# New orders of issue on four engines, and fewer clock-keeping products, in a four-layer graph network

## What was changed

The calls of the lists of TensorE, VectorE, ScalarE and GpSimd are put in another order for the whole program. The calls that compute are the same ones. The clock-keeping products stand in other places and numbers: 13, 14, 24, 4, 3, 17, 4, 2, 23, 23 before (127), and 13, 3, 6, 7, 2, 3, 7, 3, 11, 10 after (65). `keep_clock_up` takes a condition to wait for. Some waits for a free bank name another semaphore.

```diff
-            def keep_clock_up(n, unused):
+            def keep_clock_up(n, unused, before=None):
+                bank_free(before)
                 for _ in range(n):
                     nc.tensor.matmul(unused[:, 0:P], ident[:, :], ident[:, :], start=True, stop=True)
...
             keep_clock_up(13, ps["L1"])
+            keep_clock_up(3, ps["L1"])
             open_layer("L0", 0)
             project("L0", 0, None)
-            keep_clock_up(14, ps["L1"])
+            keep_clock_up(6, ps["L1"])
             pieces_transposed("L0", 0)
+            scores_0(0)
             open_layer("L0", 1)
-            scores_0(0)
             project("L0", 1, None)
-            keep_clock_up(24, ps["L1"])
+            keep_clock_up(7, ps["L1"])
             mix_0(0)
             pieces_transposed("L0", 1)
-            keep_clock_up(4, ps["L1"])
             scores_0(1)
...
             mix("L1", 1, xn["L1"])
-            keep_clock_up(17, ps_mix)
+            keep_clock_up(7, ps_mix)
             prob_transposed("L2", 0)
...
             hidden_candidate(3, 2, (hidden_done[1], 3))
-            mix_0(7)
-            scores_1(6)
+            new_state_transposed(3, 1, (ag_lo_done[3], 2))
             hidden_reset(3, 2, (r_done[1], 3))
-            new_state_transposed(3, 1, (ag_lo_done[3], 2))
             reset_products(3, 2)
+            han_projection(7)
             prob_transposed("L2", 4)
...
             update_products(2, 15, (z_done[3], 14))
-            keep_clock_up(23, ps["L0"])
+            keep_clock_up(11, ps["L0"], (layer_done["L0"], 15))
             new_state_transposed(2, 15, (ag_lo_done[2], 15))
             neighbour_sum(3, 15, (new_hN[2], 15))
             hidden_candidate(3, 15, (hidden_done[2], 15))
             hidden_reset(3, 15, (r_done[2], 15))
-            new_state_transposed(3, 14, (ag_lo_done[3], 15))
             reset_products(3, 15)
             candidate_products(3, 15, (pre_n_done[2], 15))
             update_products(3, 15, (z_done[2], 15))
-            keep_clock_up(23, ps["L0"])
+            new_state_transposed(3, 14, (ag_lo_done[3], 15))
+            keep_clock_up(10, ps["L0"])
             new_state_transposed(3, 15, (y_done, 14))
```

The lists of the other three engines change in the same manner, for example on GpSimd:

```diff
-            residual_and_bias(7)
-            rsqrt("L3", 3)
-            rsqrt("L1", 6)
-            score_pieces_0(7)
-            open_lo(3)
-            gru_diff(2, 2)
-            attention_mask("L2", 4)
+            rsqrt("L3", 3)
+            score_pieces_0(7)
+            attention_mask("L2", 4)
+            open_lo(3)
+            rsqrt("L1", 6)
+            gru_diff(2, 2)
             gru_diff(3, 1)
```

More of the change, by code:

```diff
@@ L514, in _ @@
             rsqrt("L1", 2)
-            rsqrt("L0", 4)
[L516 to L519, removed]
-            attention_mask("L1", 3)
[L521 to L525, removed]
+            attention_mask("L0", 4)
+            attention_mask("L1", 2)
+            attention_mask("L2", 1)
+            rsqrt("L3", 0)
+            rsqrt("L2", 1)
+            rsqrt("L0", 4)
+            rsqrt("L1", 3)
+            score_pieces_0(4)
+            open_lo(0)
+            residual_and_bias(4)
+            score_pieces_2(1)
+            attention_mask("L0", 5)
+            attention_mask("L1", 3)
+            rsqrt("L2", 2)
             gru_diff(1, 0)
-            attention_mask("L0", 5)
+            attention_mask("L2", 2)
             rsqrt("L0", 5)
             new_lo(1, 0)
-            rsqrt("L2", 2)
             rsqrt("L3", 1)
             score_pieces_0(5)
-            attention_mask("L2", 2)
             rsqrt("L1", 4)
+            attention_mask("L1", 4)
             open_lo(1)
             gru_diff(2, 0)
+            residual_and_bias(5)
             score_pieces_2(2)
-            attention_mask("L1", 4)
-            attention_mask("L0", 6)
+            rsqrt("L0", 6)
             new_lo(2, 0)
             gru_diff(1, 1)
-            rsqrt("L0", 6)
-            residual_and_bias(5)
+            rsqrt("L2", 3)
+            attention_mask("L0", 6)
+            residual_and_bias(6)
             new_lo(1, 1)
+            rsqrt("L1", 5)
             rsqrt("L3", 2)
-            residual_and_bias(6)
-            rsqrt("L2", 3)
+            score_pieces_0(6)
             gru_diff(3, 0)
-            rsqrt("L1", 5)
             open_lo(2)
-            score_pieces_0(6)
+            attention_mask("L2", 3)
+            gru_diff(2, 1)
+            score_pieces_2(3)
             attention_mask("L1", 5)
-            gru_diff(2, 1)
-            attention_mask("L2", 3)
-            score_pieces_2(3)
             new_lo(2, 1)
-            attention_mask("L0", 7)
             gru_diff(1, 2)
@@ L575, in _ @@
+            score_pieces_0(7)
[3 more added lines that the diff above has]
+            gru_diff(2, 2)
+            gru_diff(3, 1)
+            score_pieces_2(4)
+            attention_mask("L0", 8)
+            new_lo(2, 2)
+            attention_mask("L2", 5)
+            gru_diff(1, 3)
+            residual_and_bias(7)
+            rsqrt("L2", 5)
             rsqrt("L0", 8)
-            rsqrt("L2", 5)
-            attention_mask("L1", 7)
             new_lo(1, 3)
+            rsqrt("L3", 4)
@@ L579, in _ @@
+            score_pieces_0(8)
+            rsqrt("L1", 7)
             gru_diff(3, 2)
[L580 to L583, removed]
             open_lo(4)
             gru_diff(2, 3)
-            attention_mask("L2", 5)
             score_pieces_2(5)
+            attention_mask("L1", 7)
+            rsqrt("L0", 9)
             new_lo(2, 3)
+            gru_diff(1, 4)
+            residual_and_bias(8)
+            attention_mask("L1", 8)
@@ L614, in _ @@
[L614 to L619, removed]
+            rsqrt("L3", 6)
+            score_pieces_0(10)
+            rsqrt("L1", 9)
+            residual_and_bias(10)
+            open_lo(6)
+            gru_diff(3, 4)
+            gru_diff(2, 5)
+            score_pieces_2(7)
+            attention_mask("L1", 9)
             new_lo(2, 5)
+            rsqrt("L2", 8)
@@ L1029, in _ @@
-            add_hidden_bias(1, 1)
-            reset_gate(1, 1)
             relation_transposed(4)
+            elu_negative(5)
+            new_hi(2, 0)
+            elu_exp(5)
+            sum_hi(3, 0)
+            candidate(1, 1)
             relu_part("L2", 2)
-            new_hi(2, 0)
-            elu_negative(5)
+            relu_part("L1", 4)
+            update_gate(1, 1)
             exponentials("L2", 2)
-            candidate(1, 1)
-            elu_exp(5)
-            new_nodes(2, 0)
@@ L1039, in _ @@
-            update_gate(1, 1)
-            relu_part("L1", 4)
+            add_hidden_bias(3, 0)
+            new_hi(1, 1)
+            reset_gate(3, 0)
             copy_prob("L2", 2)
-            add_hidden_bias(3, 0)
-            sum_hi(3, 0)
-            new_hi(1, 1)
+            new_nodes(1, 1)
             exponentials("L1", 4)
-            new_nodes(1, 1)
-            reset_gate(3, 0)
+            sum_hi(2, 1)
+            relu_transposed("L0", 6)
+            candidate(3, 0)
             copy_prob("L1", 4)
-            candidate(3, 0)
@@ L1050, in _ @@
-            sum_hi(2, 1)
+            copy_values_0(6)
+            edges_in_place(2)
             open_nodes(2)
-            relu_transposed("L0", 6)
+            update_gate(3, 0)
+            add_hidden_bias(2, 1)
             open_state(2)
+            copy_pieces("L0", 6)
             open_state_hi(2)
-            copy_values_0(6)
-            update_gate(3, 0)
             reset_gate(2, 1)
-            add_hidden_bias(2, 1)
             sum_hi(1, 2)
+            relu_transposed("L2", 3)
+            relu_part("L0", 6)
@@ L1091, in _ @@
             copy_prob("L1", 5)
+            edges_in_place(3)
+            copy_values_0(7)
             update_gate(3, 1)
[L1093 to L1094 removed]
+            open_nodes(3)
             add_hidden_bias(2, 2)
[L1096 removed]
             reset_gate(2, 2)
@@ L1188, in _ @@
+            update_gate(2, 4)
+            candidate(2, 4)
+            relu_part("L0", 9)
+            relu_transposed("L2", 6)
+            sum_hi(1, 5)
             layer_1_input(8)
-            add_hidden_bias(1, 5)
             copy_values(6)
             exponentials("L0", 9)
+            add_hidden_bias(1, 5)
+            new_hi(2, 4)
+            new_nodes(2, 4)
+            copy_pieces("L2", 6)
             reset_gate(1, 5)
-            new_hi(2, 4)
-            copy_pieces("L2", 6)
-            new_nodes(2, 4)
@@ L1196, in _ @@
             relation_transposed(8)
+            update_gate(1, 5)
+            elu_negative(9)
+            sum_hi(3, 4)
+            relu_part("L2", 6)
+            elu_exp(9)
             candidate(1, 5)
-            relu_part("L2", 6)
-            update_gate(1, 5)
-            sum_hi(3, 4)
-            elu_negative(9)
             exponentials("L2", 6)
-            elu_exp(9)
-            add_hidden_bias(3, 4)
+            relu_part("L1", 8)
             reset_gate(3, 4)
             copy_prob("L2", 6)
```

(210 more changed lines are left out.)

1150 lines of the change are left out of this document (558 added, 592 removed).

## What the kernel has to compute

```python
h = relu(layernorm(x)); x = x + L0(h, adj)   # attention, softmax over the other axis, ELU, projection
h = relu(layernorm(x)); x = x + L1(h, adj)   # relation attention, 5 relations, cos time encoding
h = relu(layernorm(x)); x = x + L2(h, adj)   # graph attention
h = relu(layernorm(x)); x = x + L3(h, adj)   # 3 steps: message, neighbour sum, GRU cell
...
# L3, per step
m = einsum('bnd,de->bne', h, weight[i]); aggr = einsum('bst,bsd->btd', A, m)
r = sigmoid(i_r + h_r); z = sigmoid(i_z + h_z); n = tanh(i_n + r * h_n)
h = (1 - z) * n + z * h
```

## Where the time went without the edit

| | |
|---|---|
| time, median of 3 (lowest to highest) | 512.14 us (512.10 to 512.21) |
| span of the profiled execution | 510.0 us |
| TensorE busy | 485.9 us (95%) |
| ScalarE, VectorE, GpSimd busy | 424.5, 416.8, 362.4 us |
| share of the chain that ended last: TensorE, ScalarE, GpSimd, VectorE, issue | 74%, 9%, 8%, 5%, 4% |
| granted clock of TensorE | 0.91 from 20 to 60 us, otherwise 1.00 |

### Its profile

One profiled execution on the slowest core, in us unless ns is written; L12 is line 12 of the kernel. 1 busy time (PEld: TensorE's weight loads), 2 busy tenths in 40 slices (PEclk: granted clock), 3 DMA queues, 4 the chain that ended last, 5 costly groups with the idle time before them and its releaser, 6 DMA issues.

```text
span 510.0 us, 10677 instructions
## 1 busy us (share of the span) xinstructions
PE 485.9 (95%) x3365; PEld 421.4 (83%) x3384; DVE 416.8 (82%) x1291; ACT 424.5 (83%) x1022; POOL 362.4 (71%) x446
## 2 busy tenths in 40 slices
PE   7968898999999999999999999999999999999997
PEld 7957786888788989889888988898988887777786
DVE  4877589888989989898989898988979978777643
ACT  2877879997999899998989899989999798778641
POOL 6846586778887969797878788796977655464520
PEclk9988999999999999999999999999999999999999
DMA  6990000000000000000000000000000000000001
GB/s 178 265 291 12 2 1 3 0 2 1 2 22 1 24 1 22 1 23 1 22 2 3 21 1 22 2 22 1 23 1 23 1 22 1 21 2 21 22 1 41
DMA packets 20638, 14.40 MB, mean 28 GB/s; under 512 B 2657, under 2 KB 17761, under 8 KB 20577
## 3 DMA queue, kind: packets, MB, share of 16 engines
q1 hardware_dynamic: 19728, 13.41, 9.6%
q10 hardware_dynamic: 848, 0.23, 0.2%
HBM read 9.44 MB, written 4.19 MB: 27 GB/s over the span
## 4 chain that ended last, share of the span: by engine, by line
PE 74%; ACT 9%; POOL 8%; DVE 5%; issue 4%; DVEq 0%; POOLq 0%; ACTq 0%
PE ps_side L2616 7%; PE ps_row L2477 5%; PE ps_z L2622 4%; PE ps_z L2623 4%; PE ps_z L2624 4%; PE ps_side L2477 3%; PE ps_side L2622 3%; PE ps_row L2502 3%; PE ps_side L2623 3%; PE ps_side L2624 3%; PE ps_row L2591 3%; PE ps_L L2584 3%; PE ps_L L2483 3%; PE ps_L L2539 3%; PE ps_row L2601 3%
## 5 line engine op out<-in xcount | busy, mean ns | idle before, releaser
L425 POOL TENSOR_TENSOR diff<-hTf,gate_r 128x512 f32<-128x512 f32 x48 | 67.3, 1402 | 22.7 <-ACT gate_r L892 21.2
L792 ACT ACTIVATE prob_L<-prob_L,negm_L 128x128 f32<-128x128 f32 x188 | 73.2, 401 | 2.0 <-DVE negm_L L1674 1.9
L409 POOL TENSOR_TENSOR rstd_L<-veps_L,minus_half 128x4 f32<-128x4 f32 x63 | 69.4, 1101 | 5.2
L1629 DVE SCALAR_TENSOR_TENSOR xn_L<-x_sb,stats_L,rstd_L 128x128 f32<-128x128 f32 x192 | 55.3, 352 | 17.6 <-PE ps_L L2584 11.1
L430 POOL TENSOR_TENSOR hT_lo<-hTf,hT_hi 128x512 fp32r<-128x512 f32 x32 | 41.3, 1291 | 31.8 <-ACT hT_hi L898 31.7
L2616 PE MATMUL ps_side<-adj_sb,hN 128*128 128x128 f32 x384 | 51.4, 277 | 0.8 <-ACT hN L904 0.8
L2616 PEld LDWEIGHTS ps_side<-adj_sb,hN 128*128 128x128 f32 x384 | 47.9, 191 | 2.4 <-ACT hN L904 1.0
L1617 DVE BATCH_NORM_STATS2 stats_L<-x_sb 128x6 f32<-128x256 f32 x126 | 46.3, 421 | 1.7 <-DMA x_sb<-in_x_dram 1.1
L454 POOL TENSOR_SCALAR mask_L<-adj_sb 128x512 bf16<-128x512 int32 x31 | 47.4, 1529 | 0.0
L436 POOL TENSOR_TENSOR hT_lo<-hTf,hT_hi 128x512 fp32r<-128x512 f32 x16 | 20.7, 1295 | 35.4 <-ACT hT_hi L859 35.4
L1731 DVE SCALAR_TENSOR_TENSOR gate_r<-gate_r,hidden_n 128x512 f32<-128x512 f32 x48 | 33.0, 688 | 11.4 <-ACT gate_r L881 11.2
(11 more groups left out here) (234 smaller groups left out, 1611.1 us busy)
## 6 DMA issues: line engine op xcount, KB each, us to landing
out_dram<-x_sb SPq DMA_DIRECT2D x16, 256.0 KB, 2.3
x_sb<-in_x_dram SPq DMA_DIRECT2D x1, 768.0 KB, 7.6
adj_sb<-in_adj_dram SPq DMA_DIRECT2D x1, 768.0 KB, 6.2
x_sb<-in_x_dram SPq DMA_DIRECT2D x2, 256.0 KB, 4.3
adj_sb<-in_adj_dram SPq DMA_DIRECT2D x2, 256.0 KB, 4.7
w_ih_sb<-in_L_gnn_w_ih_dram SPq DMA_DIRECT2D x1, 192.0 KB, 4.5
w_hh_sb<-in_L_gnn_w_hh_dram SPq DMA_DIRECT2D x1, 192.0 KB, 4.4
w_l_sb<-in_L_gnn_weight_dram SPq DMA_DIRECT2D x1, 192.0 KB, 3.7
```

What stands on the lines that cost most here:

```text
L409: nc.gpsimd.tensor_tensor(rstd[u][:, :], veps[u][:, :], minus_half[:, :], ALU.pow).then_inc(rstd_done[s], 1)
L425: nc.gpsimd.tensor_tensor(diff[k][:, :], hTf[k][:, :], gate_r[k][:, :], ALU.subtract).then_inc(diff_done[k], 1)
L792: last = nc.scalar.activation(part(prob[u], b), part(prob[u], b), ACT.Exp, bias=negm[u][:, b:b + 1], scale=-1.0, accum_out=psum_row[u][:, ...
L1629: last = nc.vector.scalar_tensor_tensor(part(xn[s], b), graph(x_sb, g, b), stats[s][:, b, 1:2], rstd[s][:, b:b + 1].to_broadcast([P, D]), ...
```

## Timing with the edit

Change in run time: +3.2%.

The changed kernel takes 527.39 us (median of 4, 525.74 to 529.04) against 512.12 us of the kernel before: ratio 1.0323, 95% interval 1.0283 to 1.0363. It is slower by 15 us, outside the range that was given.

What follows compares the result with a forecast made beforehand. The prediction took the kernel as bound by TensorE where most of the new order acts. Savings of 2.25 us at the end and 1.31 us at the start, 3.56 us, gave 508.5 us, with 8 in 10 between 503.5 and 513.5 us.

Steps and rivals of the forecast that it cites:

- the range that was given: Whole kernel: 8 in 10 between 503.5 and 513.5 us, around a forecast of 508.5 us.
- nothing was expected from the middle: Middle of the program: no gain expected, since the multiplications of the layers are the same.
- a shuffle was to win or lose a few tenths of a microsecond per stretch: Middle of the program: reordering can win or lose a few tenths per stretch.
- TensorE's 0.83 us of idle time between 120 and 200 us: Between 120 and 200 us TensorE is busy 79.17 of 80 us; no order can give back more than 0.83 us.
- The way to the other side that was named: 120 to 200 us: order starves TensorE, losing 5.8 instead of 0.83 us, total 513.6 us; slower by over 0.2%: 0.20.
- The gain of 3.56 us that was added up: End and start of the kernel: shorter runs of clock-keeping products save 2.25 + 1.31 = 3.56 us.
- 0.83 and 1.42 us at the end: End: two long product runs, to 493.79 and 506.13 us, outlast states written at 492.96 and 504.71 us.
- 1.31 us at the start: Start: the run of 24 products lasts until 20.25 us, values written at 18.94 us; 1.31 us saved, passed to the end.
- the forecast 2.25: End: both overhangs of the clock-keeping products lie on the path that sets the end, 0.83 + 1.42 = 2.25 us.
- The three products added ahead of the first transposes and the eight taken out behind the first projection: Start: three more products and eight fewer were taken as even, adding nothing to the sum.

## Looking back

### Why the prediction was wrong

**The main cause.** The change made the kernel slower by 15 us because the new order of GpSimd and VectorE lays GpSimd's long operations with two SBUF inputs beside VectorE's instructions with two SBUF inputs, and those stand still until GpSimd is done. In the changed kernel VectorE loses 46.7 us in this way, 11.2 us before. With the 112 long GpSimd operations each replaced by a pair of fills, which write zeros and read nothing, and about as long (1.37 us a pair, where the operations took 1.28 to 1.39 us in the mean; their results are left out), and every order kept, VectorE loses 7.8 us and the time falls from 527.39 to 507.31 us. The middle of the program (from the first to the fourteenth of the 16 GRU results) falls from 359.3 to 337.8 us, where the kernel before has 339.1. The order itself is not the cause: with the same shorter fills (1.16 us a pair) in both kernels, the new order took 502.15 us and the old one 510.0 us. The Trainium skill, page SBUF — State Buffer, section Who interferes with whom, says that a VectorE instruction with two SBUF inputs contends with a GpSimd instruction that reads SBUF, not with one that only writes it. The runs agree for the long operations with two inputs: beside GpSimd's subtraction of two tiles the normalisation took 1.10 us in the mean in place of 0.345 us, and the 57 normalisations beside the long fills took 0.347 us. For other GpSimd operations that read SBUF they agree less (the last section).

**The step that failed: nothing was expected from the middle, and a shuffle was to win or lose a few tenths of a microsecond per stretch.** This took the sum over the middle from TensorE's busy time and in effect held every instruction's length fixed while its neighbours moved. TensorE's 0.83 us of idle time between 120 and 200 us was right as a bound on what could be won; it is no bound on what could be lost. The middle lost 20.2 us. A sign of it stood in the trace of before: one of the same VectorE instructions took 745 ns against a usual 345, and it lay beside a GpSimd subtraction.

**The way to the other side that was named**, an order that looks even but starves TensorE on the chip, at 513.6 us, had the right direction and a chance of 20%, but was priced at a loss of 5 us: it was sized for one stretch of 80 us, and the loss runs through the whole middle (4.15 us idle between 120 and 200 us in place of 0.83). Its mechanism was open; what starved TensorE was longer VectorE instructions, not the order of the dependencies.

**The gain of 3.56 us that was added up: long runs of clock-keeping products outlast their operands by 0.83 and 1.42 us at the end and by 1.31 us at the start.** That the products outlast their operands was right. With the fewer products alone, the kernel before starts its last two transposes 4.01 us after the products begin, not 5.13 us. This is 1.12 us each, and that 2.24 us in all meets the forecast 2.25 is luck. For the first the forecast took the end of a row that merges two results, 492.96 us, where the transposes needed the first of them, written at 492.36 us. For both it counted to the end of the last product's record, though the transposes start 0.16 us before that, and left out the 0.15 us between the result and the transposes. At the start the products behind the values began 0.84 us earlier, not 1.31.

The gain was not kept. The same run took 511.34 us, 0.9980 of the time before with an interval that includes 1. TensorE stood idle for longer, its granted clock fell to the lower of its two levels (1.2 in place of 2.4 GHz) for 3.4 us behind the first wait at the end, and a neighbour sum there took 2.05 us in place of 1.13. Up to the first GRU result the lower level lasted 13.6 us in place of 6.8, and this result came 1.4 us later than before. The three products added ahead of the first transposes and the eight taken out behind the first projection were called even; the first transposes began 1.15 us later (8.06 against 6.91 us), and the run of products ahead of the values still 0.71 us later (15.44 against 14.73). In the changed kernel, with the new order around the products, the start is 3.7 us and the end 2.6 us shorter than before; the products alone changed these parts by +1.4 and -1.0 us, and how the rest divides was not separated further.

**What stays open.** A blocked microsecond has no fixed price. Blocking the kernel before by 21.4 us more, by moving one operand of 48 additions from PSUM to SBUF, cost 3.6 us, and TensorE stayed busy for 78.98 of 80 us; unblocking 38.9 us of the changed kernel gave 20.1 us. That the old order had left slack behind the instructions concerned, and the new one had none, is argued from these windows; no run moved single calls to show it.

### What to carry to other kernels

When orders of VectorE and GpSimd are made anew, treat an instruction's length as depending on what runs beside it: look which VectorE instructions have both inputs in SBUF, compare their maximum with their usual time, and keep GpSimd's long operations with two inputs away from them, above all right behind the small GpSimd operation that releases them. A busy bottleneck engine bounds what a new order can win, not what it can lose. Before taking filler work out, ask what the engine will do in the wait that it filled, and look at the granted clock just behind it.

### What the runs showed of the hardware

- The one that starts later waits, whichever engine it is. This is from the kernel before with one operand of VectorE's additions moved from PSUM to SBUF, beside GpSimd's subtractions that make the low parts of the GRU state: with VectorE 30 to 97 ns earlier, 12 of these took 1.74 to 1.81 us in place of 1.29, and VectorE its usual 0.69; with GpSimd 160 to 380 ns earlier, VectorE took 1.57 to 1.68 us.
- The blocking goes instruction by instruction: of the four normalisations of one group in the changed kernel (4.22 us in place of 1.14), three lie beside one GpSimd operation each and last about as long as it (1.37 us beside 1.28 to 1.34 us).
- GpSimd operations differ in how they block. In the changed kernel, beside the attention mask of L0 and L2 (one input, 1.6 us in the mean) 31 normalisations took 439 ns in the mean and 703 at most; beside the reciprocal root of 4 columns (1.08 us) 15 took 346 ns. An instruction with one operand in PSUM was not touched: the addition of the input part took 690 ns at most in all 48 places, 16 of them beside a low part.
- One operand's place is enough: the same addition of 512 columns took 687 ns in the mean with an operand in PSUM and 1022 ns with both in SBUF, 1830 at most.
